# Values multiplied directly behind the scores, ahead of the second projection of a step

## The edit

In each step on TensorE, the multiplication of the transposed probabilities with the values (16 matmuls, `values`) stands behind the scores and ahead of `project(t, c, 1)`. It stood behind `project(t, c, 1)` (4 or 6 matmuls) and, in the first steps, its folds. Nothing is added or left out, and the lists of the other engines stay as they are.

```diff
                 if attend:
                     scores(n - 2, c % 2)
+                if live(n, 3):
+                    values(n - 3, (c - 3) % NU)
                 if proj:
                     project(t, c, 1)
                 for j in next_folds(n, 1):
                     fold(j)
-                if live(n, 3):
-                    values(n - 3, (c - 3) % NU)
                 if proj:
                     project(t, c, 2)
```

## The computation

```python
ln_out = ln(layernorm(x))                              # 16 x 64 x 256
q, k, v = fp8_linear(ln_out, wq), fp8_linear(ln_out, wk), fp8_linear(ln_out, wv)
qx = fp8_linear(ln_out, wqx)                           # 16 heads of 128; k and v have 8
kx, vx = split(cond @ w_kv_x.T)
q, k, qx, kx = ln(q), ln(k), ln(qx), ln(kx)            # over each head's 128
core = softmax(q @ k.T / sqrt(128)) @ v                # each k, v head serves two q heads
xout = softmax(qx @ kx.T / sqrt(128)) @ vx
x = x + tanh(g_xattn) * (fp8(concat(core, xout) / smooth) @ wproj.T) * scales
x = x + tanh(g_ffn) * (experts(layernorm(x)) + shared_expert(layernorm(x)))
```

## Baseline

| | before |
|---|---|
| time, median of 3 runs | 438.38 us (436.29 to 438.97) |
| time of the profiled execution | 438.61 us |
| span in the profile | 436.8 us |
| TensorE (PE) busy, matmuls | 387.8 us (89%) |
| VectorE (DVE) busy | 352.9 us (81%) |
| ScalarE (ACT) busy | 294.6 us (67%) |
| GpSimd (POOL) busy | 278.0 us (64%) |
| chain of work that ended last, share of PE | 73% |
| mean granted TensorE clock | 0.969 of full speed |

### Its profile

How to read it: one execution, slowest core, us unless ns; L and a number is a source line. 1 busy time by engine, 2 the same in 40 slices (tenths; PEclk the granted TensorE clock), 3 DMA queues, 4 the chain that set the end, 5 groups by cost and what they waited for, 6 DMA issues and landing times.

```text
span 436.8 us, 11224 instructions
## 1 busy us (share of the span) xinstructions
PE 387.8 (89%) x3626; PEld 288.6 (66%) x3626; DVE 352.9 (81%) x804; ACT 294.6 (67%) x621; POOL 278.0 (64%) x379
## 2 busy tenths in 40 slices
PE   0577799999999999999999999999998497999970
PEld 0445567667667767676766777676687286999960
DVE  5867979999999998999999999999889762334336
ACT  2598788777877777876877787787973315666510
POOL 2068866886787687688588677765574750366650
PEclk9999999999999999999999999999989688999995
DMA  8960868999980000000000000000194213444308
GB/s 209 261 228 2 106 90 259 253 287 286 243 230 3 0 0 0 0 0 0 0 0 0 0 0 0 0 2 2 33 434 194 96 67 98 124 132 136 99 22 277
DMA packets 34621, 45.57 MB, mean 104 GB/s; under 512 B 2970, under 2 KB 32031, under 8 KB 33696
## 3 DMA queue, kind: packets, MB, share of 16 engines
q1 hardware_dynamic: 26368, 35.34, 27.4%
q0 software_dynamic: 6944, 9.46, 9.9%
q10 hardware_dynamic: 1280, 0.41, 0.5%
HBM read 28.21 MB, written 24.19 MB: 120 GB/s over the span
## 4 chain that ended last, share of the span: by engine, by line
PE 73%; DVE 11%; ACT 4%; DMA 4%; issue 3%; POOL 3%; POOLq 0%; ACTq 0%; SPq 0%; DVEq 0%
PE proj_ps L972 18%; PE proj_ps L964 8%; PE score_ps L1001 8%; PE pv_ps L1024 8%; PE headT_ps L990 6%; PE out_ps L1034 6%; PE proj_ps L1138 4%; PE headT_ps L1138 3%; PE score_ps L990 3%; PE probT_ps L1010 3%; DMA cenf<-in_cen 2%; PE score_ps L1153 1%; DVE xs L1702 1%; DVE arena L1326 1%; PE pv_ps L1153 1%
## 5 line engine op out<-in xcount | busy, mean ns | idle before, releaser
L972 PE MATMUL proj_ps<-arena 128*128 128x512 f16 x384 | 100.0, 383 | 3.0 <-DVE arena L1356 3.0
L1364 DVE BATCH_NORM_STATS2 st<-rot 128x6 f32<-128x256 f32 x192 | 72.6, 419 | 10.6 <-ACT rot L710 10.0
L572 POOL TENSOR_TENSOR rot<-rot,cw 128x512 f32<-128x512 f32 x64 | 77.9, 1238 | 2.5
L710 ACT ACTIVATE rot<-proj_ps 128x512 f32<-128x512 f32 x96 | 56.1, 585 | 7.6 <-PE proj_ps L972 6.0
L972 PEld LDWEIGHTS proj_ps<-arena 128*128 (+1 forms) x384 | 32.5, 98 | 32.3 <-issue 3.8
L642 POOL DMA_INDIRECT ybuf<-arena,bslot x31 | 30.5, 984 | 31.3 <-DVE bslot L1612 14.6
L731 ACT ACTIVATE rot<-rot,cw 128x128 f32<-128x128 f32 x128 | 40.9, 391 | 11.0 <-POOL cw L566 10.4
L578 POOL TENSOR_TENSOR reg<-reg,rinv 128x512 f32<-128x512 f32 x32 | 33.4, 1044 | 21.9 <-DVE rinv L1374 21.9
L964 PE MATMUL proj_ps<-arena 128*128 128x512 f16 x192 | 46.7, 379 | 0.6 <-POOL arena L528 0.6
L1024 PEld LDWEIGHTS pv_ps<-reg,vv 64*128 64x128 f32 x512 | 31.1, 187 | 12.9 <-issue 9.7
L990 PE MATMUL headT_ps<-idf,rot 128*128 128x128 f32 x256 | 38.5, 273 | 0.1
(11 more groups left out here) (229 smaller groups left out, 850.2 us busy)
## 6 DMA issues: line engine op xcount, KB each, us to landing
zbuf<-fill SPq DMA_DIRECT2D x1, 16576.5 KB, 65.5
arena<-in_wffn SPq DMA_DIRECT2D x4, 1536.0 KB, 13.4
arena<-zbuf SPq DMA_DIRECT2D x30, 128.5 KB, 2.2
wkv_stage<-in_wkvN SPq DMA_DIRECT2D x1, 2048.0 KB, 15.4
wp_sb<-in_wpT POOLq DMA_DIRECT2D x1, 2048.0 KB, 16.4
wp_sb<-ybuf SPq DMA_DIRECT2D x8, 256.0 KB, 4.5
xs<-in_x SPq DMA_DIRECT2D x2, 512.0 KB, 5.5
vv<-in_wqN POOLq DMA_DIRECT2D x1, 1024.0 KB, 12.5
```

The costliest lines, as they stand in the source:

```text
L572: gp.tensor_tensor(r, r, cw[:, 4 * i:4 * i + 4].unsqueeze(2).to_broadcast([P, 4, D]), ALU.mult)\
L710: act.activation(raw[c % 2][i], proj_ps[i % 2][:, :], ACT.Copy).then_inc(proj_evac, 1)
L972: mm = pe.matmul(ps, lhs, w[kind][:, ch, 512 * b:512 * b + 512], start=(k == 0), stop=(k == 3))
L1364: ins = ve.bn_stats(st[:, 4 * i + h:4 * i + h + 2, :].rearrange("p h s -> p (h s)"), raw[c % 2][i][:, h * D:(h + 2) * D].rearrange("p (h d ...
```

## Measured

Change in run time: +1.2%.

The changed kernel takes 443.33 us (median of 4 runs, 440.95 to 444.61), beside 437.71 us (4 runs) of the kernel before: 5.6 us or 1.2% slower, ratio 1.0123 with a 95% interval of 1.0064 to 1.0182.

A forecast was written before the change was run, and what follows sets the result against it. The prediction took TensorE to bound the attention steps. To 438.5 us without loss it added 29 x 0.25 = 7 us of waits and about 1 us of hand-over, giving 446.5 us, with a range from 439 to 454 us.

The forecast's parts named there:

- TensorE is the limit in the attention: Attention steps: TensorE busy 69.96 of 70 us, so any added wait lengthens the kernel by its length unless another wait shrinks.
- The size of the waits: TensorE ahead of the moved values: 0.22, 0 and 0.52 us in three steps, mean 0.25, 7 us over 29 steps.
- 1 us for hand-overs: Values waiting for ScalarE's copy: about 1 us in all for the hand-over by semaphore, estimated.
- the three steps read: Attention steps where values would start at 218.82, 201.09 and 210.79 against copy ends at 219.04, 201.38 and 210.27.
- They recur: Wait at the values returns in each of 29 steps, since a later TensorE makes ScalarE's copy later too.
- the way to no loss: ScalarE, 16 us free in 70, gets ahead while TensorE waits; time stays 438.5 us; chance of within 1% 0.25.
- Values ready earlier bring nothing: After the values: VectorE reads them over 2 us after they end, behind its own queue, so no gain.
- VectorE passing on the delay of the second projection: Second projection some 1.2 us later; nearly full VectorE may pass part on, widening the range upwards.
- The change removes no work: TensorE's attention steps: the change only takes away what stood between scores and values; no gain was counted.

## Review

### Why the prediction was right, and what it left out

**The main cause.** Directly behind the scores, TensorE has to wait for ScalarE to copy the transposed probabilities out of PSUM, in two of every four steps: 0.57 us in the first step of a tile (c = 0) and 0.29 us in the second (c = 1), 7.3 us over the attention. A gain of 3.0 us that the new order brings takes back a part. With this wait alone taken away, by multiplying with a constant in the same place, the kernel is 3.0 us faster than the kernel before (ratio 0.9933, 0.9890 to 0.9976) where the change makes it 5.6 us slower. With the copy merely moved ahead of another one on ScalarE, it is 2.5 us faster (0.9944).

**TensorE is the limit in the attention, so its waits lengthen the kernel by their own length.** Said, and right: it was busy for 69.96 of 70 us there in the kernel before and for 68.54 us after, and hardly any other wait shrank: the largest such gain between two steps is 0.5 us.

**The size of the waits.** The prediction took 0.25 us as the mean of three steps and added 1 us for hand-overs: 8 us over 29 steps. Measured are 7.3 us, and that this is so close is partly luck. Each of a tile's four steps has a wait of its own, and the three steps read left out the second that doesn't wait: with all four kinds the rows read give a mean of 0.185 us, or 5.4 us. Two longer waits in the last tile (0.73 us, and 1.19 us where 0.22 us was there before), where ScalarE has other work in its list, make up for most of it. The 1 us had no row behind it; the traces show 0.05 to 0.06 us from the end of the copy to the start of the values, in 16 waits, some 0.9 us in all.

**They recur.** The prediction let the wait recur in each step, because ScalarE's copy hangs on TensorE's own projections. It recurs in each tile, but in two of its four steps. The reason given is right: in the third to seventh tile the copy ends 1.59 to 1.64 us (c = 0) and 1.31 us (c = 1) behind the start of the scores, in the kernel before and in the kernel after alike. ScalarE, though a quarter idle, never gets ahead, so the way to no loss that the prediction named, a ScalarE that gets ahead while TensorE waits, didn't come about. Idle time of an engine is no slack in a chain that the waiting engine itself starts.

**Values ready earlier bring nothing.** Said, and right: in the changed kernel they end at 213.37 in a step in which VectorE starts to read them at 216.59.

**VectorE passing on the delay of the second projection.** Feared as a reason for more. It doesn't: with the values multiplied by a constant, so that the wait is gone but the second projection still comes behind the values, a tile takes 35.24 us, less than the 35.66 us of before.

**What failed: "The change removes no work".** Right of the instructions, but the sum took from it that nothing is gained. The new order costs TensorE 0.105 us less in each step, 3.0 us in all. That is the missing term: 7.3 - 3.0 = 4.3 us in the attention, where 8 us were forecast. The kernel lost 5.6 us in all and took 443.33 us, where 446.5 us were forecast with a range from 439 to 454 us. The term can be read in the trace of before. The timeline there, TensorE's matmuls (PE) and weight loads (PEld) around the values; starts in the first column:

```profile
218.81 0.55 PEld L972 LDWEIGHTS proj_ps<-arena 128*128 x4
219.78 0.97 PEld L1024 LDWEIGHTS pv_ps<-reg,vv 64*128 64x128 f32 x16 [0.42 <-issue]
220.88 0.55 PEld L972 LDWEIGHTS proj_ps<-arena 128*128 x4
221.54 0.58 PEld L990 LDWEIGHTS headT_ps<-idf,rot 128*128 128x128 f32 x4
```

```profile
217.73 1.15 PE L1001 MATMUL score_ps<-kT,qT 128*64 128x64 f32 x32
...
220.88 1.04 PE L972 MATMUL proj_ps<-arena 128*128 128x512 f16 x4
221.75 0.60 PE L990 MATMUL headT_ps<-idf,rot 128*128 128x128 f32 x4
```

The second projection started at 218.82 and the values at 219.78. A projection of 4 matmuls took 0.87 us ahead of the transposes of heads (221.75 - 220.88), whose weights were loaded 0.21 us early, under its last matmul. Ahead of the values it took 219.78 - 218.82 = 0.96 us: their first weights were loaded only together with their first matmul, and PEld stood idle for 0.42 us before. With two projections back to back, 8 matmuls take 205.69 - 203.96 = 1.73 us, twice the 0.87. The 0.1 us belongs to the border between a projection and the values, which the change removes. That the late weight load is the reason is not shown: no run tested it, and the projections' own first weights come just as late behind the scores and behind the values (218.81 for matmuls from 218.82, 220.88 for matmuls from 220.88). The Trainium skill, "TensorE: Matmul & The Clock Gate", section "Step-by-step: what each phase is for", says that TensorE pulls a weight load ahead of matmuls in flight if the row groups don't conflict or it goes to the background buffer. This trace agrees for the heads' 128-row weights behind a projection (0.21 us early) and shows no such lead for the values' 64-row ones behind the same.

**What is left.** 4.3 us are traced to waits and gains in the attention, and the medians differ by 5.6 us, with an interval of 2.8 to 8.0 us. In the two profiled executions, most of the rest is 2.0 us behind the last step less 0.9 us ahead of the first; part of the 2.0 us is a longer stay at the lower clock. In four other kernels the stretch behind the last step took from 112.1 to 113.7 us, beside 112.3 and 114.3 us here, and the 113.7 us came with the old order on TensorE. So the stretch varies by itself, but no run told whether the change adds to it, and that stays open.

### What to carry to other kernels

When work is moved up on a saturated engine, ask what the instruction in between was covering: here one copy of 0.59 us on another engine. Then count the cover in every kind of step, from start to start, since steps of different kinds wait differently. A wait of this sort can be answered at its source: letting ScalarE do the awaited copy first turned a loss of 1.2% into a gain of 0.6% with the same order on TensorE. In the kernel without that wait the same edit gained nothing (ratio 0.9996). And the order of matmuls has a price of its own even when nothing waits, so take start-to-start times for each neighbour from the trace.

### What the runs showed that was not expected

The border between a projection and the values costs TensorE 0.1 us: 0.96 against 0.87 us for the same four matmuls. Taking it away was worth 0.42 us of the 35.66 us of a tile once no wait stood against it (values multiplied by a constant).

A turn of ScalarE's loop costs it some 0.3 us once a tile, and in the changed order this shows in the time. In the step with c = 0, ScalarE stands idle for 0.29 us ahead of its first copy, with the loop's branch in the chain; this accounts for c = 0 waiting 0.57 us and c = 1 only 0.29 us. In the last tile, which isn't in the loop, that idle time is gone and the wait at c = 0 is 0.27 us. No run changed the loop, so this is read from the traces alone. The Trainium skill, "Advanced Engine Details and Errata", section "Control Flow Timing", gives about 51 ns for a branch and about 108 ns for a compare with branch; the idle time here is longer than the two together.
